# The depthwise stages of levels 0 and 1: tiles reserved, cleared and given their first weights one stage sooner

## What was changed

The tiles `x`, `band`, `eye`, `high`, `low` and `zero` of a depthwise stage belong to a new class `Cpe`, made before the stage ahead of it. That stage, once its own work on an engine is issued, runs the clearing (POOL, DVE and, at level 0, ACT), and loads the identity and the first band and centres it. In the depthwise stage the first loads of rows wait for nothing, and rows and bands are waited for by separate semaphores. The products are the same.

```diff
-def first_conv(nc, name, src, weights, dst, bias, beside):
+def first_conv(nc, name, src, weights, dst, bias, beside, ahead):
...
+        ahead.take(v[-len(ahead.names):])
+        v = v[:-len(ahead.names)]
...
+                if k == NU:
+                    ahead.sp_first(sp)
...
             aside.sp_end(sp)
+            ahead.sp_last(sp)
...
+            ahead.pool_last(pool)
...
+            ahead.act_last(act)
...
+            ahead.dve_last(dve)
...
+class Cpe:
+    names = ("band_loaded", "x_zeroed", "centred_first", "zero_made", "blanked")
+    def __init__(self, nc, ctx, name, bands, eye, size, G, K, M, blocks, KB, split):
+        self.bands, self.eye, self.name, self.split = bands, eye, name, split
+        self.size, self.G, self.K, self.M, self.blocks, self.KB = size, G, K, M, blocks, KB
+        self.TURNS = C // G // KB
+        self.BUF, self.RING = min(3, self.TURNS), 5
+        sb = lambda nm, shape, dtype=F32: ctx.enter_context(nc.sbuf_tensor(name + nm, shape, dtype))
+        ring = lambda nm, count, shape, dtype=F32: [sb(f"{nm}{k}", shape, dtype) for k in range(count)]
+        self.x = ring("x", self.BUF, [P, KB, blocks, size + 6])
+        self.band = ring("band", self.BUF, [P, KB, 7, M])
+        self.one = sb("eye", [P, M])
+        self.high = ring("high", self.RING, [P, 7, P], F32R if split else F32)
+        self.low = ring("low", self.RING if split else 0, [P, 7, P], F32R)
+        self.zero = sb("zero", [P, 7, P]) if split else None
+    def take(self, sems):
+        self.band_loaded, self.x_zeroed, self.centred, self.zero_made, self.blanked = sems
+    def load_band(self, sp, t, done):
+        sp.dma_start(self.band[t % self.BUF][:], self.bands[:, t * self.KB:(t + 1) * self.KB, :, :]).then_inc(done, 16)
+    def centre(self, pool, t, done):
+        to = self.band[t % self.BUF][:, :, 3, :]
+        pool.tensor_tensor(to, to, self.one[:].unsqueeze(1).broadcast_to([P, self.KB, self.M]), ALU.add).then_inc(done, 1)
+    def sp_first(self, sp):
+        sp.dma_start(self.one[:], self.eye).then_inc(self.band_loaded, 16)
+        self.load_band(sp, 0, self.band_loaded)
+    def sp_last(self, sp):
+        sp.wait_ge(self.band_loaded, 32)
+    def pool_last(self, pool):
+        for t in self.x:
+            pool.memset(t[:], 0.0).then_inc(self.x_zeroed, 1)
+        pool.wait_ge(self.band_loaded, 32)
+        self.centre(pool, 0, self.centred)
+    def dve_last(self, dve):
+        if self.split:
+            dve.memset(self.zero[:], 0.0).then_inc(self.zero_made, 1)
+            dve.wait_ge(self.zero_made, 1)
+            for t in self.low:
+                dve.tensor_copy(t[:], self.zero[:]).then_inc(self.blanked, 1)
+        else:
+            for t in self.high:
+                dve.memset(t[:], 0.0).then_inc(self.blanked, 1)
+    def act_last(self, act):
+        if self.split:
+            act.wait_ge(self.zero_made, 1)
+            for t in self.high:
+                act.activation(t[:], self.zero[:], ACT.Copy).then_inc(self.blanked, 1)
+def cpe_groups(nc, own, src, dst, beside=None):
...
-                if t < BUF:
-                    sp.wait_ge(zeroed, t + 1)
-
                 reach(sp, summed, (t - BUF + 1) * KB)
-                sp.dma_start(band[t % BUF][:], bands[:, t * KB:(t + 1) * KB, :, :]).then_inc(loaded[t % BUF], 16)
+                if t > 0:
+                    own.load_band(sp, t, band_loaded[t % BUF])
                 for g in range(G):
                     for b in range(blocks):
...
-            sp.dma_start(one[:], eye).then_inc(eye_loaded, 16)
...
-            for k in range(BUF):
-                pool.memset(x[k][:], 0.0).then_inc(zeroed, 1)
-            pool.wait_ge(eye_loaded, 16)
             for k in range(KS):
                 t, at = divmod(k, KB)
-                if at == 0:
-                    pool.wait_ge(loaded[t % BUF], LOADS * (t // BUF + 1))
-                    to = band[t % BUF][:, :, 3, :]
-                    pool.tensor_tensor(to, to, one[:].unsqueeze(1).broadcast_to([P, KB, M]), ALU.add).then_inc(centred, 1)
+                if at == 0 and t:
+                    pool.wait_ge(band_loaded[t % BUF], 16 * (t // BUF + (t % BUF > 0)))
+                    own.centre(pool, t, centred)
                 if split:
                     pool.wait_ge(x_rounded, k + 1)
                     reach(pool, summed, k - RING + 1)
...
-            if k < RING:
-                eng.wait_ge(blanked, BLANKED)
-            eng.wait_ge(centred, t + 1)
+            reach(eng, centred, t)
...
+                    if at == 0:
+                        pe.wait_ge(loaded[t % BUF], X_LOADS * (t // BUF + 1))
                     products = ((high[k % RING], x[t % BUF][:, at]),)
...
-            if split:
-                dve.memset(zero[:], 0.0).then_inc(zero_made, 1)
-                dve.wait_ge(zero_made, 1)
-                for t in low:
-                    dve.tensor_copy(t[:], zero[:]).then_inc(blanked, 1)
-                dve.wait_ge(blanked, BLANKED)
-            else:
-                for t in high:
-                    dve.memset(t[:], 0.0).then_inc(blanked, 1)
...
-            if split:
-                act.wait_ge(zero_made, 1)
-                for t in high:
-                    copy(t[:], zero[:]).then_inc(blanked, 1)
...
 
                         t, at = divmod(k, KB)
+                        if at == 0:
+                            act.wait_ge(loaded[t % BUF], X_LOADS * (t // BUF + 1))
                         copy(x_high[k % RING][:], x[t % BUF][:, at]).then_inc(x_rounded, 1)
...
+                if ahead and s == NB + 1:
+                    ahead.sp_first(sp)
...
+            if ahead:
+                ahead.sp_last(sp)
...
+            if ahead:
+                pool.wait_ge(x1_parted, 2 * NB)
+                ahead.pool_last(pool)
...
+            if ahead:
+                ahead.act_last(act)
...
+            if ahead:
+                ahead.dve_last(dve)
...
-        first_conv(nc, "conv0_", a.x_pairs, a.conv0_w, hx[0], raw("conv0_b"), beside=lambda c: Start(nc, n, a, c))
+        first = ctx.enter_context(ExitStack())
+        cpe0 = Cpe(nc, first, "cpe0_", a.band[0], a.eye[0], S0, 2, *BLOCKS[0], 4, split=True)
+        first_conv(nc, "conv0_", a.x_pairs, a.conv0_w, hx[0], raw("conv0_b"), beside=lambda c: Start(nc, n, a, c), ahead=cpe0)
+        cpe_groups(nc, cpe0, hx[0], cpe[0], beside=lambda c: Prepare(nc, n, a, c))
+        first.close()
         for l in range(3):
-            if l == 0:
-                cpe_groups(nc, f"cpe{l}_", hx[l], a.band[l], a.eye[l], cpe[l], S0, 2, *BLOCKS[l], 4, split=True,
-                           beside=lambda c: Prepare(nc, n, a, c))
-            elif l == 1:
-                cpe_groups(nc, f"cpe{l}_", hx[l], a.band[l], a.eye[l], cpe[l], SIZE[l], 4, *BLOCKS[l], 8, split=False)
             if l < 2:
                 pointwise_threshold(nc, n, f"fc{l}_", cpe[l], a.fc1_w[l], h1[l], SIZE[l], col(n.scale, ("fc1", l)),
                                     col(n.shift, ("fc1", l)), a.swap)
+                aggregate_large(nc, n, f"ag{l}_", h1[l], xj[l], l, (a.mask, a.limit), n.padded_later if l == 0 else ())
             else:
                 head_of_level(nc, n, f"hd{l}_", l, hx[l], a.cpe_w[l], a.fc1_w[l], level_h, h1[l])
-            if l < 2:
-                aggregate_large(nc, n, f"ag{l}_", h1[l], xj[l], l, (a.mask, a.limit), n.padded_later if l == 0 else ())
-            else:
                 aggregate_small(nc, n, f"ag{l}_", level_h, xj[l], l)
-            grapher(nc, n, f"gr{l}_", l, h1[l], xj[l], hx[l], a.block_w[l], skip[l], hx[l + 1], SKIP_ROWS[l])
+            second = ctx.enter_context(ExitStack())
+            cpe1 = Cpe(nc, second, "cpe1_", a.band[1], a.eye[1], SIZE[1], 4, *BLOCKS[1], 8, split=False) if l == 0 else None
+            grapher(nc, n, f"gr{l}_", l, h1[l], xj[l], hx[l], a.block_w[l], skip[l], hx[l + 1], SKIP_ROWS[l], ahead=cpe1)
+            if l == 0:
+                cpe_groups(nc, cpe1, hx[1], cpe[1])
+            second.close()
```

More of the change, by code:

```diff
@@ L255, in first_conv @@
                                               "copied", "mixed", "joined", "scaled", *[f"slab_loaded_{k}" for k in range(SLABS)],
-                                              *[f"stored_{k}" for k in range(OUTS)], *aside.names))
+                                              *[f"stored_{k}" for k in range(OUTS)], *aside.names, *ahead.names))
+        ahead.take(v[-len(ahead.names):])
+        v = v[:-len(ahead.names)]
         w_loaded, w_step, zeroed, v_made, last_v, mids_summed, ends_summed, copied, mixed, joined, scaled = v[:11]
@@ L1058, in _ @@
             add_back(NU - 1)
-def cpe_groups(nc, name, src, bands, eye, dst, size, G, K, M, blocks, KB, split, beside=None):
+class Cpe:
[44 more added lines that the diff above has]
+                act.activation(t[:], self.zero[:], ACT.Copy).then_inc(self.blanked, 1)
@@ L1068, in cpe_groups @@
+def cpe_groups(nc, own, src, dst, beside=None):
```

(30 more changed lines are left out.)

## What the kernel has to compute

```python
hx = _conv(x, conv0_w, conv0_b, 1)                        # 64 channels, 128x128
for l in range(4):                                        # levels of the encoder, 128, 64, 32, 16
    # _block, its first line: a 7x7 convolution of each channel by itself, added to its input
    h = hx + _conv(hx, blk_cpe_w[l], blk_cpe_b[l], 3, groups=C)
    h = _bn(_pw(h, fc1_w, fc1_b), fc1_g, fc1_be)          # 1x1 convolution
    xj = _mr_xj(h, K)                                     # masked maximum over shifted differences
    g = gelu(_bn(_pw(concat([h, xj]), gc_w, gc_b)))
    y = hx + ls1 * _bn(_pw(g, fc2_w, fc2_b))
    y = y + ls2 * _bn(_pw(gelu(_bn(_pw(y, ffn_w1))), ffn_w2))
    h = relu(_bn(y, enc_g, enc_be)); skips.append(h)
    hx = _pool(h)                                         # 2x2 maximum
```

## Where the time went without the edit

| | |
|---|---|
| time, median of 2 runs (lowest to highest) | 2056.86 us (2053.96 to 2059.77) |
| the profiled execution: its time, its span | 2055.77 us, 2054.2 us |
| span of the 8 cores | 2047.6 to 2054.2 us |
| busy, whole span: PE, DVE, ACT, POOL | 67%, 66%, 56%, 49% |
| level 0 depthwise, 124 to 155 us: PE busy, granted clock | 31.00 of 31.00 us, 1.00 |
| level 0 depthwise, waits of PE from 93 to 225 us | one, 25.2 us, for the first product |
| before it, 78 to 93 us: PE busy, granted clock, DMA share | 0.00 of 15.00 us, 0.50, 0.67 |
| level 1 depthwise, 1037 to 1080 us: PE busy, granted clock | 39.48 of 43.00 us, 0.94 |
| before it, 1020 to 1037 us: PE busy, granted clock, DMA share | 0.00 of 17.00 us, 0.50, 0.89 |

### One profiled run, no edit

How to read it: one execution, slowest core, us unless ns; L and a number is a source line. 1 busy time by engine, 2 the same in 40 slices (tenths; PEclk the granted TensorE clock), 3 DMA queues, 4 the chain that set the end, 5 groups by cost and what they waited for, 6 DMA issues and landing times. The chain is left out here.

```text
span 2054.2 us, 24679 instructions; the slowest of 8 cores (2047.6 to 2054.2 us)
## 1 busy us (share of the span) xinstructions
PE 1376.4 (67%) x5760; PEld 623.0 (30%) x5760; DVE 1346.7 (66%) x1784; ACT 1151.3 (56%) x1447; POOL 1016.2 (49%) x573
## 2 busy tenths in 40 slices
PE   7599646666666666639773666553344798958595
PEld 3399301111111111104370111211233343435373
DVE  5443259999999999947621999356243777655353
ACT  2344359999999999929722998331321221233444
POOL 5332069999999999704302995202001554421020
PEclk9799879999999999969986999676556899979697
DMA  7543670051040020069435010510204412432423
GB/s 145 129 111 91 163 116 1 1 74 10 1 82 1 1 42 1 1 133 220 112 58 105 1 21 1 115 33 14 54 2 93 107 35 58 98 88 71 106 61 97
DMA packets 229285, 136.28 MB, mean 66 GB/s; under 512 B 127362, under 2 KB 207340, under 8 KB 228380
## 3 DMA queue, kind: packets, MB, share of 16 engines
q1 hardware_dynamic: 229148, 134.71, 31.5%
HBM read 88.98 MB, written 45.69 MB: 66 GB/s over the span
## 5 line engine op out<-in xcount | busy, mean ns | idle before, releaser
L1686 POOL TENSOR_TENSOR ag_D<-ag_X 128x2048 f32<-128x2048 f32 (+23 forms) x245 | 706.8, 2907 | 175.0 <-DMA ag_X<-h 148.6
L1756 PE MATMUL ag_slot<-ag_S,ag_w 128*128 128x512 bf16 x1248 | 373.3, 381 | 237.5 <-DVE ag_J L1800 186.7
L1800 DVE TENSOR_TENSOR ag_J<-ag_J,ag_slot 128x1024 f32<-128x1024 f32 x300 | 353.2, 1218 | 28.0 <-PE ag_slot L1756 20.4
L1810 DVE SCALAR_TENSOR_TENSOR ag_J<-ag_slot,ag_J 128x1024 f32<-128x1024 f32 (+16 forms) x433 | 361.5, 889 | 2.0 <-PE ag_slot L1756 0.2
L1723 ACT ACTIVATE ag_slot<-ag_D 128x1024 f32<-128x1024 f32 x312 | 320.4, 1028 | 54.4 <-DVE ag_J L1810 39.0
L1708 ACT ACTIVATE ag_A<-ag_D 128x2048 f32<-128x2048 f32 x156 | 295.6, 1895 | 2.4 <-POOL ag_D L1686 1.4
L1756 PEld LDWEIGHTS ag_slot<-ag_S,ag_w 128*128 128x128 bf16 x1248 | 78.0, 96 | 586.7 <-issue 586.2
L1749 PE MATMUL ag_dist<-ag_A,ag_given 128*32 128x512 f32 x1248 | 169.4, 613 | 3.9 <-issue 0.7
L2168 POOL TENSOR_TENSOR gr_x_parts<-gr_x,gr_x_parts 64x512 fp32r<-64x512 f32 x42 | 56.7, 1349 | 210.1 <-ACT gr_x_parts L2200 205.7
L742 PE MATMUL dc_mids<-dc_v,dc_w_sum 128*128 128x512 f32 (+4 forms) x264 | 112.9, 578 | 54.0 <-POOL dc_v L723 29.5
L1715 ACT ACTIVATE ag_S<-ag_dist,ag_limit 128x512 bf16<-128x512 f32 x156 | 118.7, 761 | 0.1
(11 more groups left out here) (324 smaller groups left out, 2176.7 us busy)
## 6 DMA issues: line engine op xcount, KB each, us to landing
ag_X<-h SPq DMA_DIRECT2D x8, 1024.0 KB, 15.2
xj<-ag_J SPq DMA_DIRECT2D x8, 1024.0 KB, 10.7
cpe_band<-in_band SPq DMA_DIRECT2D x10, 616.0 KB, 4.6
gr_hj<-h SPq DMA_DIRECT2D x21, 256.0 KB
gr_hj<-xj SPq DMA_DIRECT2D x21, 256.0 KB
gr_j<-xj SPq DMA_DIRECT2D x21, 256.0 KB
gr_x<-hx SPq DMA_DIRECT2D x42, 128.0 KB
cpe_x<-hx SPq DMA_DIRECT2D x48, 104.7 KB
```

The source lines that it names most:

```text
L1686: pool.tensor_tensor(self.tile_part(self.d[u % self.DEPTH][:], u, piece), self.span(g, axis, there, there + hi - lo), self.span(g, axis, l ...
L1756: mm = self.nc.tensor.matmul(self.slot[v % self.SLOTS][:, b, :], self.w[:, weights + 2 * h + b, :], self.s[u % 3][:], start=False, stop=Tr ...
L1800: dve.tensor_tensor(best, best, new, ALU.max).then_inc(self.dve_steps, 1)
L1810: dve.scalar_tensor_tensor(out=best, in0=self.slot_part(v, lo, hi), scalar=-1.0, in1=best, op0=ALU.mult, op1=ALU.max)\
```

## Forecast, written ahead of the run

The prediction took PE to bound both depthwise stages from their first product on. Level 0's 4.4 us plus level 1's 3.4 us (4.6 less a 1.2 us later start) gave 7.8 us off 2056.9, so 2049 us, range 2043 to 2055.

## On the chip

Change in run time: -0.32%.

| | before | after |
|---|---|---|
| time, median of all runs | 2058.5 us (34 runs) | 2050.9 us (35 runs) |
| ratio after to before, 95% interval | | 0.9968 (0.9956 to 0.9979), about 6.6 us |
| the profiled execution: its time, span of the slowest core | 2055.8, 2054.2 us | 2049.8, 2047.7 us |
| span, median of the 8 cores | 2052.1 us | 2043.4 us |
| busy: PE, DVE, ACT, POOL | 67, 66, 56, 49% | 67, 66, 56, 49% |

The slowest core of the profiled execution after is core 3; before it was core 1. The ratio leaves disturbed executions out, the medians of the table do not.

A forecast was written before the change was run, and what follows sets the result against it.

The forecast's parts named there:

- PE bounds these stages from their first product on: Both depthwise stages: PE limits them after the first product, being busy 31.00 of 31.00 us in the middle of level 0.
- Rows asked for 1.8 us sooner land 1.8 us sooner: Start of both depthwise stages: without the wait for a cleared tile, rows land about 1.8 us sooner.
- A shorter queue: Level 0 start: with no band ahead of the rows, another 1 us; level 1 was given no such term.
- a danger: Rival: DMA queues, 0.67 and 0.89 busy, set the rows' landing and the drain grows; about 2058 us, no separate chance given.
- Centring, table load and expansion leave the path: Behind the rows' landing: 1.6 us go at level 0 (centring, first expansions), 2.8 us at level 1 (table load too).
- The way to the first product: Depthwise stage start to PE's first product: 4.4 us shorter at level 0, 4.6 us at level 1.
- The stages ahead: Clearing costs nothing ahead of level 0; ahead of level 1 DVE ends late and the start slips about 1.2 us.
- The sum: Whole kernel: 4.4 us from level 0 plus net 3.4 us from level 1, 7.8 us off 2056.9.

## Afterwards

### Why the prediction was right in size, with misses that nearly cancel

**What made the kernel faster.** The first band of each depthwise stage, 616 KB, is loaded and centred during the stage ahead, so the first rows find no band before them in the DMA queues, and no centring, table load or expansion is left behind their landing. With only that half of the change (identity, band and centring ahead, all clearing left in place) the kernel took 0.9949 and 0.9955 of the time before in two runs (about 10 us less). With only the other half, the clearing, it took 1.0017 (3.5 us more). The whole change took 0.9968, 6.6 us less; the forecast was 2049 us, 7.8 us less than a time before of 2056.9.

**PE bounds these stages from their first product on: right.** First product to next stage took 129.3 us before and 129.1 after at level 0, 47.3 and 47.0 at level 1. Every microsecond off the way to the first product arrived at the end of these stages.

**Rows asked for 1.8 us sooner land 1.8 us sooner: right at level 1, in part at level 0.** Before, the rows were asked for 2.0 us (level 1) and 1.9 us (level 0) after the stage's start, after the change at once. At level 1 they took nearly the same time to arrive whenever they left: 7.8 and 8.1 us from the first request to the product that waits for them in two traces of the changed kernel, and 8.0 and 8.3 us with the clearing left in the stage, where they are asked for 1.6 us later. At level 0 asking 1.5 us sooner was worth about 1 us: the first product came 10.0 and 10.1 us after the stage's start with everything ahead, 11.2 and 10.9 us with the clearing left in the stage.

**A shorter queue is worth 1 us at level 0 and nothing at level 1: mis-sized at both.** From the first request for rows to the instruction that waits for them (centring before, PE or ACT after) it took 9.6 us at level 1 before and 7.8 after, so 1.8 us; at level 0 9.8 and 8.2, so 1.6 us. With the next turn's band put back ahead of the first rows it was 9.5 us again at level 1, so there the band is the whole term. At level 0 it was 8.6 us, so the band ahead of the rows explains 0.4 us and the rest stays open. The prediction had read the load share of 0.89 at the start of level 1 only as a danger. With the DMA engines that full, bytes taken out of the way of the rows count. The Trainium skill, "DMA: Bandwidth & Descriptors", section "Issuing engines are not separate DMA queues", says that DMAs run on the same 16 DMA engines and interleave, whichever engine started them; the run with the band put back is in line with it, as the first product of level 1 came 2 us later, 0.4 us of it the issue.

**Centring, table load and expansion leave the path: right.** At level 1 these were the 2.85 us from centring to first product (1034.22 to 1037.07 us before), and after the change PE's wait ended at the rows' DMA. At level 0 the time behind the landing went from 3.5 to 1.9 us, the forecast 1.6 us less. The Trainium skill, "ScalarE: Activation LUTs", section "What ACT_TABLE_LOAD costs", gives 1283 ns for the load itself; the trace has 1.28 us, at level 1 before on the path and after beside the rows. At level 0 that load was hidden before, since ACT made it when it cleared its matrices. With the clearing alone ahead it stood behind centring on all eight cores, and the way from stage start to first product became 16.2 us instead of 15.2, though the rows were asked for 1.0 us sooner.

**The way to the first product, added up.** Level 1: 2.0 us for asking sooner, 1.8 for the queue, 2.8 behind the rows, 6.6 of the 6.7 us by which stage start to first product shrank (14.5 to 7.8; forecast 4.6). Level 0: 1.9, 1.6 and 1.6 us, 5.1 of 5.2 us (15.2 to 10.0; forecast 4.4).

**The stages ahead: right at level 1, not shown at level 0.** At level 1 the clearing on DVE, free only at the end of the grapher, was forecast to hold the next stage back by 1.2 us; it was 1.4 us (a median of 4.2 us before, 5.6 us on every core after). What clearing ahead gains there is little more: 13.8 us from the last work of the grapher to the first product with the clearing of level 1 left in its stage, 13.4 and 13.7 us in two traces with it ahead. At level 0 the preparation was forecast to cost the stage ahead nothing, and the drain agrees in the first pair of traces (8.9 us before, 8.8 after; 10.2 in the second trace of the changed kernel). But the depthwise stage of level 0 began at 78.6, 79.4 and 79.7 us in the three traces of kernels whose first stage is unchanged, and at 79.7 to 83.8 us in the eight of kernels that prepare something in it. Its first product came at 94.1, 94.9 and 94.9 us without preparation and at 89.8 to 93.6 us in the seven traces with the band ahead. So level 0 gained 4.3 us in the first pair of traces and 2.4 us by the means of these groups, not 5.4. Whether the longer first stage comes from the band's 616 KB among its own loads and stores or from chance was not isolated.

**The sum: right because misses nearly cancel.** The ways to the first product gained more than forecast, for the queue above all. Against that stand two losses for which the prediction had no term: 1.1 us in the first stage, and aggregation of level 1, which the change does not touch, 2.7 us longer on the median core (187.1 to 189.8) and 4.8 us on the slowest (187.7 to 192.5). From the start of the program 4.3 us at level 0 and 5.4 at level 1, less 2.7, are 7.0 us, beside 8.7 us in the median span and 6.5 us in that of the slowest core; of the rest, 0.9 us lies in aggregation of level 0, which the change does not touch either. That the time came out 1.2 us from the forecast gain of 7.8 us is in part luck.

**What the loss in aggregation is.** In it the granted clock falls to 1.2 GHz for about 3 us, one to three times, with PE busy 39.20 of the 58 us ahead of such a fall. In aggregation of level 1 such a dip appeared on 24 of 40 cores in the five traces of kernels that clear the level 1 tiles in the grapher's drain (5, 3, 4, 6 and 6 of 8), and on 6 of 48 in the six traces of kernels that do not (0, 1, 2, 0, 2 and 1). These counts leave out the low clock of the stage's start and end. With only that clearing put back, one core of eight had one. So the dips go with the clearing of level 1 in the drain; how work that ends some 80 us before that stage begins brings them about stays open. That they are the distance between 0.9968 for all of the change and 0.9949 and 0.9955 for the band alone is not shown, since the run with that clearing put back gave 0.9959 and all these intervals touch.

**Not settled.** The times are too coarse to say whether the two levels add up to the whole: with level 0 alone prepared ahead the kernel took 0.998 of the time before (0.9967 to 0.9994), with level 1 alone 0.9998 (0.9972 to 1.0023), and these intervals are as wide as a level's gain. The start of the level 0 stage differs between two traces of one and the same changed kernel by 2.8 us (79.7 and 82.5), so the gain of level 0 is read from many traces and not from one kernel's total.

### What to carry to other kernels

When a stage starts with a burst of loads, look at what stands in the DMA queues ahead of the bytes that the first product needs, and at what stands behind their landing; constants such as weights can be loaded and prepared in the stage ahead. Clearing that runs while those loads travel is already hidden, but for the part that the loads themselves wait for (1.6 us here). Moved ahead, it is free only on an engine that is idle at the end of the stage ahead, and otherwise lengthens that drain, here by 1.4 us, about as much as it saves. Look also at what hid behind the work that moves: with the clearing of level 0 moved ahead alone, a table load of 1.28 us came onto the path. Measure such a change from the start of the program as well as from the start of the stage, since the stage that takes over the work can grow. Do the two halves of it apart, since here one alone did at least as well as both.

### What the runs showed of the hardware that was not expected

- The granted clock of TensorE fell from 2.4 to 1.2 GHz for about 3 us in steady work: on core 3 of the changed kernel 4 us at a mean of 0.67 at 1174 us, after 58 us at 1.00 with PE busy 39.20 us. In two traces of the changed kernel the dips lay at about 86, 126 and 164 to 168 us from the stage's start, on different cores.
- Five DVE casts of 128x896 took 5.52 us and more on all eight cores while POOL cleared tiles beside them for most of that time (before), and 2.77 us on all eight after POOL was done (after); five ACT copies of the same size took 4.31 and 4.29 us.
